# Two stacked depthwise convolutions: second convolution's statistics interleaved with evictions, its crossed halves moved sooner, and one normalized copy moved from ScalarE to GpSimd

## The chip, the cores and the metric

The kernel runs on one core of a Trainium2 chip. The core has four engines that compute, each with its own instruction queue that is worked off in order: TensorE (PE, matmuls into PSUM), VectorE (DVE), ScalarE (ACT) and GpSimd (POOL, which does not touch PSUM here). A fifth queue, SyncE (SP), issues DMAs and waits for semaphores. The metric is the device time of one execution in microseconds (us); lower is better.

## The reference

The input x is fp32 of shape (4, 96, 128, 128): 4 batches, 96 channels, images of 128x128.

```python
def _gn(v, G=32, eps=1e-05):          # 32 groups of 3 channels
    g = v.reshape(B_, G, C_ // G, H_, W_)
    m = jnp.mean(g, axis=(2, 3, 4), keepdims=True)
    s = jnp.var(g, axis=(2, 3, 4), keepdims=True)
    return ((g - m) / jnp.sqrt(s + eps)).reshape(v.shape)

x = x + _L0_conv_ref(_gn(x), w1, w3, w5, alpha)   # alpha0*x + depthwise 1x1, 3x3, 5x5, weighted by alpha
x = x + _L1_conv_ref(_gn(x), w, b)                # one 3x3 kernel for all channels, plus a bias
```

So there are two steps of the same form: normalize each group of 3 channels over its own image, convolve each channel by itself, add to x. The first convolution is one 5x5 kernel per channel; the second is a 3x3 kernel that all channels share.

## The kernel before, in words

**Units.** The 96 channels are cut into 16 units of 6 channels: one group of 3 channels lives on partitions 0 to 63, another on 64 to 127. An image's 128 rows are two halves of 64 rows (`e`, 0 or 1), one row per partition. In the code and here X is the first normalization and convolution, Y the second; b is the batch (0 to 3), c the channel in the group (0 to 2). `xt` holds x in place, from load to store.

**Convolution.** A convolution over the rows is a matmul with a banded 64x64 matrix, one per column tap, in fp16 with a high part (`gn_hi`) and a low part (`gn_lo`) of the normalized x. Four matmuls cover a channel: for half 0 ("plain") the result lies on the partitions of its own group, for half 1 ("crossed") on the partitions of the other group. The rows across the border of the two image halves come by a small detour: after `gn_lo` of all four batches is there, `edges_out` (L210 to L225) writes border rows to DRAM (`edge_scratch`), `edges_in` (L227 to L239) reads them back, shifted, as `halo`, and `edge` (L410) adds them by 4 more matmuls per channel. Only `edge` ends a channel's sum: its matmuls raise `conv_done`.

**What each engine does for a unit.** ACT normalizes each batch twice: an fp32 copy `gn_f` (L552) and the fp16 `gn_hi` (L553). POOL subtracts, `gn_lo = gn_f - gn_hi` (`low_part`, L868). PE convolves. For X, DVE adds all of PSUM to `xt` (`evacuate`, L698: one 128-partition instruction for the plain half, two 64-partition ones for the crossed). For Y, DVE adds the plain halves; ACT copies the crossed halves to `cross` (`cross_over`, L562, two instructions per channel) and POOL adds those to `xt` (`cross_add`, L877). DVE takes the statistics (L642, two instructions per batch), of X from the loaded x, of Y from x after the first convolution. Two small matmuls (`mean_product` L440, `var_product` L447) sum them over partitions; between them DVE works on the deviations (`deviations`), behind them DVE and one square root on ACT (L531) make scale and shift (`affine`). One such round serves X of one unit and Y of an earlier one.

**The pipeline.** Everything runs in periods j. In period j PE convolves X of unit j, then Y of unit j-2. ACT, released by the scale and shift of round j+2, normalizes X of unit j+1 and Y of unit j-1 for the next period, and moves the crossed halves of Y of unit j-2 in between; its third crossed half comes at the head of the next period. In program order ACT does, per period: square root, cross 2 of the unit before, X b0 to b3, Y b0 to b2, cross 0, Y b3, cross 1. POOL follows the same order. DVE does: plain half 1 of the old Y, deviations, plain half 2, affine, X statistics of unit j+2 (three batches), nine evictions of X, X statistics of the last batch, eight Y statistics, plain half 0 of Y. PSUM has one place per channel and half, shared by X and Y: PE may start X of the next unit's channel c only when DVE and ACT have emptied Y's channel c.

**The DMA queue.** SP issues nearly all DMAs in one order, and blocks at each wait. Per period j (the loop over `PERIODS`): `edges_out` of Y of unit j-2 (L221, L224; after its `gn_lo`), the bands of unit j+1 (L304), in even periods the saving of kernel windows (L285), `edges_in` of Y (L238; after the edges landed), two batches of loads (odd periods, L251) or stores (even periods, L264), `edges_out` of X of unit j+1 (L216, L217), the third batch, `edges_in` of X, the fourth batch.

Of the kernel before, what the change touches and what calls it, by code (L numbers as in the profile page):

```python
# [5 lines left out]
def preact_conv_stack(nc: bass.Bass, x: bass.AP, w1: bass.AP, w3: bass.AP, w5: bass.AP, alpha: bass.AP,  # L6
# [9 lines left out]
    ALU = mybir.AluOpType  # L16
# [3 lines left out]
    NB, C, H, W = x.shape  # L20
# [33 lines left out]
    with ctx:  # L54
# [38 lines left out]
        xt = sb("xt", [P, NX, NB, 2, CG, 2, W])  # L93
        gn_f = sb("gn_f", [P, 2 * NF, CG, 2, W])
        gn = [sb(f"gn{s}", [P, 2, 2, 2, NB, CG, WP], fp16) for s in "XY"]
# [55 lines left out]
        f_done = [sem(f"f_done{s}") for s in "XY"]  # L151
        lo_split_done = [sem(f"lo_split_done{s}") for s in "XY"]
        lo_done = [sem(f"lo_done{s}") for s in "XY"]
        NORM_OPS = 8
# [26 lines left out]
        def f_slot(s, i, b):  # L181

            if split(s, i):
                return (NF * s + b) % (2 * NF)
            return NF * s + (NB * i + b) % NF

        def crossed(i, c):
# [183 lines left out]
        def _(pe):  # L371
# [107 lines left out]
            for i in range(PERIODS):  # L479
# [21 lines left out]
                elif i < NU:  # L501
                    conv(X, i, 0, None, i + 2 if i > 2 else None)
                    conv(X, i, 1)
                    edge(X, i, 0)
                    edge(X, i, 1)
                    conv(X, i, 2)
                    edge(X, i, 2)
# [12 lines left out]
        def _(act):  # L520
# [12 lines left out]
            def normalize(s, i, batches=range(NB), both=True):  # L533
# [8 lines left out]
                for b in batches:  # L542
# [3 lines left out]
                    if both:  # L546
                        if k >= NF:
                            act.wait_ge(lo_done[s], k - NF + 1)
                        if i == 1 - s:
                            act.wait_ge(lo_done[X], NB)  # L550
                            act.wait_ge(lo_split_done[X], 2)
                        nc.scalar.activation(gn_f[:, f_slot(s, i, b), :, :, :], src, ACT.Identity, **by)  # L552
                    nc.scalar.activation(gn_hi[s][:, i % 2, :, b, :, PAD:PAD + W].rearrange("p e c w -> p c e w"), src,  # L553
# [37 lines left out]
            for j in range(2, NU + 1):  # L591
# [4 lines left out]
                if j + 1 < NU:  # L596
                    normalize(X, j + 1)
                    normalize(Y, j - 1, (0, 1, 2))
                    cross_over(y, 0)
                    normalize(Y, j - 1, (3,))  # L600
                    cross_over(y, 1)
                else:
                    normalize(Y, j - 1, both=j < NU)
                    cross_over(y, 0)
                    cross_over(y, 1)
# [12 lines left out]
        def _(dve):  # L618
# [42 lines left out]
            def affine(n):  # L661
# [13 lines left out]
                for s in (X, Y):  # L675
                    last = unit_of(s, n - 2)
                    if last is not None:
                        dve.wait_ge(hi_done[s], NB * (last + 1))
                nc.vector.scalar_tensor_tensor(out=g_mul[:, n % 2, :], in0=newton[:, :], scalar=1.5 * G_SCALE, in1=r0,
                                               op0=ALU.add, op1=ALU.mult).then_inc(norm_step, 1)  # L680
# [61 lines left out]

            def y_stats(i):
                dve.wait_ge(evac_done[X], CG * (i + 1))
                for b in range(NB):
                    st = stats_of(Y, i, b)
                st.then_inc(stats_done, 1)

# [66 lines left out]
            for i in range(3, PERIODS):  # L815
                y = i - LAG
                evacuate(Y, y - 1, 1)
                if i <= NU:
# [11 lines left out]
                if i < NU:  # L830
                    for c in range(CG):
                        evacuate(X, i, c)
                    if i + 2 < NU:
                        x_stats(i + 2, NB - 1)
                    y_stats(i)
                evacuate(Y, y, 0)
            evacuate(Y, LAST, 1)
            evacuate(Y, LAST, 2)

        @block.gpsimd  # L840
        def _(pool):
# [19 lines left out]
            def low_part(s, i, batches=range(NB)):  # L861
# [3 lines left out]
                for b in batches:  # L865
                    k = NB * i + b
                    pool.wait_ge(hi_done[s], k + 1)
                    nc.gpsimd.tensor_tensor(gn_lo[s][:, i % 2, :, b, :, PAD:PAD + W].rearrange("p e c w -> p c e w"),  # L868
# [86 lines left out]
```

## Time and profile before

| | |
|---|---|
| time, median of 2 runs | 421.59 us (420.02 and 423.17) |
| the profiled execution | 419.77 us, its span 418.0 us |
| mean granted TensorE clock | 0.914 |
| busy, share of the span | PE 76%, DVE 76%, ACT 73%, POOL 63% |
| DMA | 70.01 MB, 167 GB/s on average |

No engine is busy all the time, so the time is set by waits from engine to engine. The page's chain of waits is the first thing to read; then the timeline of one period, engine by engine, where a bracket at a row's end gives the time that the engine sat idle before it and what released it.

### The profile page before, as it was taken

The page shows a single profiled execution, that of the slowest core. Times are in us where ns is not written, and L with a number is a line of the kernel's source. Part 1 is how long each engine was busy: PE and PEld are TensorE (multiplying, and loading weights), DVE is VectorE, ACT ScalarE, POOL GpSimd, SP SyncE. Part 2 cuts the span into 40 slices and gives each one's busy share as a digit, 9 for nine tenths or more (in the row PEclk, how much of TensorE's full clock was granted, in tenths as well). Part 3 has the DMA queues.
Part 4 walks back from the last instruction along what each step waited for, and adds up shares of the span by engine and source line. Part 5 has one row for each costly group of instructions (what it writes and reads, how often), then busy time and mean ns, then how long its engine had stood idle before and what let it go on. Part 6 is the DMA issues. An engine that isn't in the chain of part 4 may idle for free.

```text
span 418.0 us, 12579 instructions
## 1 busy us (share of the span) xinstructions
PE 317.0 (76%) x5206; PEld 277.1 (66%) x5206; DVE 318.5 (76%) x688; ACT 304.0 (73%) x372; POOL 261.8 (63%) x206
## 2 busy tenths in 40 slices
PE   2491585853979797979787898979788779898440
PEld 2371373742979797978676778977767669896330
DVE  7872899981797989897979596978889686689620
ACT  1307247079987999998999797969898969966320
POOL 6415055048785878786878585858686858855601
PEclk9998596995899999989999898989999999999685
DMA  7579489201597669667997679766977617701965
GB/s 154 159 183 227 133 185 187 76 3 44 137 213 166 190 194 233 182 167 208 202 220 196 190 175 225 183 187 187 219 175 194 191 56 209 195 23 36 272 172 151
DMA packets 113213, 70.01 MB, mean 167 GB/s; under 512 B 4732, under 2 KB 110084, under 8 KB 113156
## 3 DMA queue, kind: packets, MB, share of 16 engines
q1 hardware_dynamic: 106464, 65.90, 61.9%
q10 hardware_dynamic: 6692, 3.30, 3.3%
q8 instruction: 41, 0.67, 0.7%
q14 instruction: 16, 0.13, 0.1%
HBM read 41.10 MB, written 28.09 MB: 166 GB/s over the span
## 4 chain that ended last, share of the span: by engine, by line
DVE 31%; SPq 28%; DMA 14%; PE 9%; ACT 7%; issue 5%; ACTq 2%; POOL 1%; POOLq 0%; DVEq 0%
DVE xt L698 15%; DVE stats L642 11%; PE ps L378 9%; SPq L238 5%; SPq L264 5%; DMA edge_scratch<-gnX 4%; DMA xt<-in_x_dram 4%; SPq L251 3%; SPq L304 3%; SPq L216 3%; ACT gn_f L552 3%; SPq L224 2%; SPq L221 2%; DMA haloX<-edge_scratch 2%; ACT gnX L553 2%
## 5 line engine op out<-in xcount | busy, mean ns | idle before, releaser
L378 PE MATMUL ps<-gnX,band 64*64 64x512 f16 x2880 | 188.9, 409 | 42.7 <-DVE xt L698 31.0
L378 PEld LDWEIGHTS ps<-gnX,band 64*64 64x64 f16 x2880 | 165.6, 189 | 60.4 <-issue 52.7
L698 DVE SCALAR_TENSOR_TENSOR xt<-ps,unscale,xt 128x512 f32<-128x512 f32 (+1 forms) x194 | 143.6, 748 | 40.4 <-PE ps L378 37.9
L642 DVE BATCH_NORM_STATS2 stats<-xt 128x6 f32<-128x384 f32 x256 | 121.2, 546 | 11.9 <-DMA xt<-in_x_dram 11.2
L868 POOL TENSOR_TENSOR gnX<-gn_f,gnX 128x768 f16<-128x768 f32 x60 | 92.6, 1543 | 58.7 <-ACT gnX L553 58.7
L552 ACT ACTIVATE gn_f<-xt,g_add,g_mul 128x768 f32<-128x768 f32 x120 | 122.1, 1017 | 4.9 <-DVE g_add L682 4.3
L378 PE MATMUL ps<-gnY,band 64*64 64x512 f16 x1728 | 107.0, 387 | 6.7 <-DVE xt L698 6.7
L868 POOL TENSOR_TENSOR gnY<-gn_f,gnY 128x768 f16<-128x768 f32 x60 | 92.6, 1543 | 31.0 <-ACT gnY L553 31.0
L378 PEld LDWEIGHTS ps<-gnY,band 64*64 64x64 f16 x1728 | 94.1, 187 | 15.0 <-issue 8.3
L877 POOL TENSOR_TENSOR xt<-xt,cross 128x512 f32<-128x512 f32 x47 | 61.5, 1310 | 47.4 <-ACT cross L562 47.3
L562 ACT ACTIVATE cross<-ps,unscale 64x512 f32<-64x512 f32 x94 | 64.2, 683 | 22.4 <-PE ps L378 20.7
L553 ACT ACTIVATE gnX<-xt,g_add,g_mul 128x768 f16<-128x768 f32 x64 | 64.6, 1014 | 1.1 <-DVE g_add L682 1.1
L553 ACT ACTIVATE gnY<-xt,g_add,g_mul 128x768 f16<-128x768 f32 x64 | 64.6, 1014 | 0.0
L531 ACT ACTIVATE std<-var,eps_t 128x8 f32<-128x8 f32 x19 | 5.7, 301 | 70.7 <-DVE var L665 70.7
L378 PE MATMUL ps<-haloX,halo_wX 60*64 60x512 f16 x192 | 20.8, 394 | 6.8 <-DMA haloX<-edge_scratch 6.7
L378 PE MATMUL ps<-haloY,halo_wY 35*64 35x512 f16 x192 | 20.8, 393 | 4.4 <-DMA haloY<-edge_scratch 4.3
L440 PE MATMUL ps_s<-stats,ones_mean 64*64 64x32 f32 x76 | 6.2, 235 | 23.1 <-DVE stats L642 22.2
L440 PEld LDWEIGHTS ps_s<-stats,ones_mean 64*64 64x64 f32 x76 | 6.5, 153 | 25.3 <-issue 16.3
L649 DVE TENSOR_REDUCE ps_s<-ps_s 128x8 f32<-128x32 f32 x19 | 3.8, 198 | 14.8 <-PE ps_s L440 14.8
L378 PEld LDWEIGHTS ps<-haloX,halo_wX 60*64 60x64 f16 x192 | 8.0, 108 | 9.6 <-DMA haloX<-edge_scratch 9.2
L378 PEld LDWEIGHTS ps<-haloY,halo_wY 35*64 35x64 f16 x192 | 8.3, 108 | 8.3 <-DMA haloY<-edge_scratch 6.3
L447 PEld LDWEIGHTS ps_s<-stats,ones_var 64*64 64x64 f32 x76 | 6.9, 166 | 6.2 <-DVE stats L658 4.2
(78 smaller groups left out, 97.2 us busy)
## 6 DMA issues: line engine op xcount, KB each, us to landing
out_dram<-xt SPq DMA_DIRECT2D x56, 384.0 KB, 4.8
xt<-in_x_dram SPq DMA_DIRECT2D x48, 384.0 KB, 6.0
band<-diag_scratch SPq DMA_DIRECT2D x48, 160.0 KB, 2.9
haloX<-edge_scratch SPq DMA_DIRECT2D x32, 185.2 KB
xt<-in_x_dram SPq DMA_DIRECT2D x20, 192.0 KB, 4.6
xt<-in_x_dram ACTq DMA_DIRECT2D x12, 192.0 KB, 5.0
out_dram<-xt SPq DMA_DIRECT2D x12, 192.0 KB, 3.6
haloY<-edge_scratch SPq DMA_DIRECT2D x30, 55.5 KB
```

The costliest lines, as they stand in the source:

```text
L216: eng.dma_start(edge_dram[s][p, g, 0:2, side, :, :].rearrange("h r e -> r h e"), src).then_inc(edges_landed[s], 16)
L238: eng.dma_start(halo[s][R * g:R * g + n, p, :, :, :].rearrange("r b c w -> r (b c w)")[:, 0:EDGE], bass.AP(src.tensor, src.offset + taps[0 ...
L264: eng.dma_start(out[b, c:c + 2 * CG, :, :].rearrange("c (e p) w -> p (c e) w", e=2), xt[HALVES[g], m % NX, b, :, :, :, :].rearrange("p u c ...
L378: mm = nc.tensor.matmul(ps[to, c, half, :], weights(rows, half), moving(rows, half), start=first, stop=last)
L440: nc.tensor.matmul(ps_s[rows, 0:8 * NB], ones_mean[rows, :], stats[rows, n % 2, :, :, :, :].rearrange("h s b e (d t) -> h (s b e d) t", d= ...
L552: nc.scalar.activation(gn_f[:, f_slot(s, i, b), :, :, :], src, ACT.Identity, **by)
L553: nc.scalar.activation(gn_hi[s][:, i % 2, :, b, :, PAD:PAD + W].rearrange("p e c w -> p c e w"), src, ACT.Identity, **by).then_inc(hi_done ...
L562: cr = nc.scalar.activation(cross[to, c, :, :].rearrange("p b w -> p (b w)"), ps[frm, c, 1, :], ACT.Identity, scale=unscale[frm, NU * CG:N ...
L642: st = nc.vector.bn_stats(stats[:, q_of(at, i) % 2, at, b, e, :], flat[:, SUB * e:SUB * (e + 1)])
L698: ev = nc.vector.scalar_tensor_tensor(out=here, in0=ps[frm, c, half, :].rearrange("h (b w) -> h b w", b=NB), scalar=unscale[rows, at:at + ...
L868: nc.gpsimd.tensor_tensor(gn_lo[s][:, i % 2, :, b, :, PAD:PAD + W].rearrange("p e c w -> p c e w"), gn_f[:, f_slot(s, i, b), :, :, :], gn_ ...
L877: nc.gpsimd.tensor_tensor(here, here, cross[:, c, :, :], ALU.add).then_inc(cross_added, 1)
```

## The change

Five edits belong together.

1. ACT's order: after Y b0 of unit j-1 comes cross 0 of unit j-2, then Y b1, cross 1, and Y b2 and b3 last (before: cross 0 after b2, cross 1 after b3).
2. For the last batch of Y of units 1 to 14 (`by_pool`) ACT no longer makes the fp32 copy; POOL computes it from `xt` by a `tensor_scalar` just ahead of its `low_part` of that batch, into a fifth buffer of `gn_f`. 14 instructions move.
3. DVE evicts Y's plain half 0 ahead of the Y statistics and plain half 1 between those of batches 0, 1 and 2, 3 (before: half 0 behind all of them, half 1 at the head of the next period).
4. PE's mean product comes at the 13th of the 15 groups of matmuls of X's channel 0 (before: the second) and the variance product at the eighth of channel 1 (before: the eighth of channel 0), from unit 3 on.
5. DVE waits also for POOL's copy before it overwrites the scale (`f_last_done`).

```diff
@@ -91,7 +91,7 @@
         xt = sb("xt", [P, NX, NB, 2, CG, 2, W])
-        gn_f = sb("gn_f", [P, 2 * NF, CG, 2, W])
+        gn_f = sb("gn_f", [P, 2 * NF + 1, CG, 2, W])
         gn = [sb(f"gn{s}", [P, 2, 2, 2, NB, CG, WP], fp16) for s in "XY"]
@@ -150,6 +150,7 @@
         lo_split_done = [sem(f"lo_split_done{s}") for s in "XY"]
+        f_last_done = sem("f_last_done")
         lo_done = [sem(f"lo_done{s}") for s in "XY"]
@@ -182,7 +183,13 @@
                 return (NF * s + b) % (2 * NF)
+            if by_pool(s, i, b):
+                return 2 * NF
             return NF * s + (NB * i + b) % NF
+
+        def by_pool(s, i, b):
+
+            return s == Y and 1 <= i < LAST and b == NB - 1
@@ -499,8 +506,8 @@
                 elif i < NU:
-                    conv(X, i, 0, None, i + 2 if i > 2 else None)
-                    conv(X, i, 1)
+                    conv(X, i, 0, None, i + 2 if i > 2 else None, 12, None)
+                    conv(X, i, 1, None, i + 2 if i > 2 else None, None, 7)
                     edge(X, i, 0)
@@ -544,12 +551,13 @@
                     if both:
-                        if k >= NF:
+                        if k >= NF and not by_pool(s, i, b):
                             act.wait_ge(lo_done[s], k - NF + 1)
...
                             act.wait_ge(lo_split_done[X], 2)
-                        nc.scalar.activation(gn_f[:, f_slot(s, i, b), :, :, :], src, ACT.Identity, **by)
+                        if not by_pool(s, i, b):
+                            nc.scalar.activation(gn_f[:, f_slot(s, i, b), :, :, :], src, ACT.Identity, **by)
                     nc.scalar.activation(gn_hi[s][:, i % 2, :, b, :, PAD:PAD + W].rearrange("p e c w -> p c e w"), src,
@@ -595,10 +603,11 @@
                     normalize(X, j + 1)
-                    normalize(Y, j - 1, (0, 1, 2))
+                    normalize(Y, j - 1, (0,))
                     cross_over(y, 0)
-                    normalize(Y, j - 1, (3,))
+                    normalize(Y, j - 1, (1,))
                     cross_over(y, 1)
+                    normalize(Y, j - 1, (2, 3))
                 else:
@@ -676,6 +685,8 @@
                         dve.wait_ge(hi_done[s], NB * (last + 1))
+                        if by_pool(s, last, NB - 1):
+                            dve.wait_ge(f_last_done, last)
                 nc.vector.scalar_tensor_tensor(out=g_mul[:, n % 2, :], in0=newton[:, :], scalar=1.5 * G_SCALE, in1=r0,
@@ -740,11 +751,12 @@
-            def y_stats(i):
+            def y_stats(i, batches=range(NB)):
                 dve.wait_ge(evac_done[X], CG * (i + 1))
-                for b in range(NB):
+                for b in batches:
                     st = stats_of(Y, i, b)
-                st.then_inc(stats_done, 1)
+                if b == NB - 1:
+                    st.then_inc(stats_done, 1)
@@ -814,7 +826,8 @@
                 y = i - LAG
-                evacuate(Y, y - 1, 1)
+                if i == LAG + 1 or i > NU:
+                    evacuate(Y, y - 1, 1)
                 if i <= NU:
@@ -832,8 +845,11 @@
                         x_stats(i + 2, NB - 1)
-                    y_stats(i)
                 evacuate(Y, y, 0)
+                if i < NU:
+                    y_stats(i, (0, 1))
+                    evacuate(Y, y, 1)
+                    y_stats(i, (2, 3))
             evacuate(Y, LAST, 1)
@@ -864,6 +880,14 @@
                     k = NB * i + b
+                    if by_pool(s, i, b):
+                        n = q_of(s, i)
+                        pool.wait_ge(affine_ready, n + 1)
+                        pool.wait_ge(lo_done[s], k)
+                        nc.gpsimd.tensor_scalar(gn_f[:, f_slot(s, i, b), :, :, :], x_of(i)[:, b, :, :, :],
+                                                g_mul[:, n % 2, NB + b:NB + b + 1], g_add[:, n % 2, NB + b:NB + b + 1],
+                                                ALU.mult, ALU.add).then_inc(f_last_done, 1)
+                        pool.wait_ge(f_last_done, i)
                     pool.wait_ge(hi_done[s], k + 1)
...
                                             gn_f[:, f_slot(s, i, b), :, :, :],

```

ACT, one iteration of its loop before the change, from the last copies of X on (`gn_f` with `gnY` is one batch of Y, `cross` one channel's crossed half):

```order
L552 ACTIVATE gn_f<-xt,g_add,g_mul 128x768
L553 ACTIVATE gnY<-xt,g_add,g_mul 128x3x2x128
L552 ACTIVATE gn_f<-xt,g_add,g_mul 128x768
L553 ACTIVATE gnY<-xt,g_add,g_mul 128x3x2x128
L552 ACTIVATE gn_f<-xt,g_add,g_mul 128x768
L553 ACTIVATE gnY<-xt,g_add,g_mul 128x3x2x128
L562 ACTIVATE cross<-ps,unscale 64x512 x2
L552 ACTIVATE gn_f<-xt,g_add,g_mul 128x768
L553 ACTIVATE gnY<-xt,g_add,g_mul 128x3x2x128
L562 ACTIVATE cross<-ps,unscale 64x512 x2
L531 ACTIVATE std<-var,eps_t 128x8
```

The same stretch of ACT's queue with the change:

```order
L560 ACTIVATE gn_f<-xt,g_add,g_mul 128x768
L561 ACTIVATE gnY<-xt,g_add,g_mul 128x3x2x128
L570 ACTIVATE cross<-ps,unscale 64x512 x2
L560 ACTIVATE gn_f<-xt,g_add,g_mul 128x768
L561 ACTIVATE gnY<-xt,g_add,g_mul 128x3x2x128
L570 ACTIVATE cross<-ps,unscale 64x512 x2
L560 ACTIVATE gn_f<-xt,g_add,g_mul 128x768
L561 ACTIVATE gnY<-xt,g_add,g_mul 128x3x2x128 x2
L538 ACTIVATE std<-var,eps_t 128x8
```

One batch of Y stands ahead of the first crossed half instead of three, so three batches now stand behind it, and one `gn_f` is gone.

POOL, one period with the change, from the X batches on:

```order
L892 TENSOR_TENSOR gnX<-gn_f,gnX 128x3x2x128 x4
L892 TENSOR_TENSOR gnY<-gn_f,gnY 128x3x2x128 x3
L901 TENSOR_TENSOR xt<-xt,cross 128x4x128
L887 TENSOR_SCALAR gn_f<-xt,g_mul,g_add 128x768
L892 TENSOR_TENSOR gnY<-gn_f,gnY 128x3x2x128
L901 TENSOR_TENSOR xt<-xt,cross 128x4x128 x2
```

Before, the row of L887 was not there; the rest of POOL's order is the same.

DVE with the change, from the last X evictions of a period to the mean's first instruction of the next:

```order
L709 SCALAR_TENSOR_TENSOR xt<-ps,unscale,xt 64x4x128 x2
L651 BN_STATS stats<-xt 128x6 x2
L709 SCALAR_TENSOR_TENSOR xt<-ps,unscale,xt 128x4x128
L651 BN_STATS stats<-xt 128x6 x4
L709 SCALAR_TENSOR_TENSOR xt<-ps,unscale,xt 128x4x128
L651 BN_STATS stats<-xt 128x6 x4
L658 TENSOR_REDUCE ps_s<-ps_s 128x8
```

Before, ten statistics stood in one run, followed by the two evictions of Y's plain halves.

## Rows read from the trace of the kernel before

**Rows 1.** The page's chain that ended last, by engine.

```profile
DVE 31%; SPq 28%; DMA 14%; PE 9%; ACT 7%; issue 5%; ACTq 2%; POOL 1%; POOLq 0%; DVEq 0%
```

**Rows 2.** Waits of the whole run: waiter and releaser, total us, times, longest.

```profile
PE ps L378 <- DVE xt L698: 37.7, 16, 5.9
```

**Rows 3.** Timeline of DVE at a period's end: start, length, instruction, count.

```profile
223.86 4.22 DVE L642 BATCH_NORM_STATS2 stats<-xt 128x6 f32<-128x384 f32 x9
228.00 1.39 DVE L698 SCALAR_TENSOR_TENSOR xt<-ps,unscale,xt 128x512 f32<-128x512 f32 x2
```

**Rows 4.** Timeline of SP: where it starts each period (first edges of Y).

```profile
192.55 1.54 SPq L221 DMA_DIRECT2D edge_scratch<-gnY  x1
...
214.31 0.59 SPq L221 DMA_DIRECT2D edge_scratch<-gnY  x1
...
237.09 1.08 SPq L221 DMA_DIRECT2D edge_scratch<-gnY  x1
...
281.43 0.98 SPq L221 DMA_DIRECT2D edge_scratch<-gnY  x1
```

**Rows 5.** Timeline of PE: first edge matmuls of Y, periods 4, 7, 8, 13, 15.

```profile
139.90 0.38 PE L378 MATMUL ps<-haloY,halo_wY 35*64 35x512 f16 x2
...
202.23 0.11 PEld L378 LDWEIGHTS ps<-haloY,halo_wY 35*64 35x64 f16 x4 [0.33 <-DMA haloY<-edge_scratch]
...
224.28 0.41 PE L378 MATMUL ps<-haloY,halo_wY 35*64 35x512 f16 x4 [0.24 <-DMA haloY<-edge_scratch]
...
335.41 0.41 PE L378 MATMUL ps<-haloY,halo_wY 35*64 35x512 f16 x4
...
374.22 0.38 PE L378 MATMUL ps<-haloY,halo_wY 35*64 35x512 f16 x2
```

**Rows 6.** Timeline of ACT in period 8: cross 0, Y b3, cross 1.

```profile
224.81 1.38 ACT L562 ACTIVATE cross<-ps,unscale 64x512 f32<-64x512 f32 x2 [0.37 <-PE ps L378]
226.22 1.03 ACT L552 ACTIVATE gn_f<-xt,g_add,g_mul 128x768 f32<-128x768 f32 x1
227.15 1.01 ACT L553 ACTIVATE gnY<-xt,g_add,g_mul 128x768 f16<-128x768 f32 x1
228.19 1.38 ACT L562 ACTIVATE cross<-ps,unscale 64x512 f32<-64x512 f32 x2
```

**Rows 7.** Timeline of POOL in period 8: low part of Y b3, a crossed half's addition.

```profile
228.31 1.54 POOL L868 TENSOR_TENSOR gnY<-gn_f,gnY 128x768 f16<-128x768 f32 x1 [0.76 <-ACT gnY L553]
229.81 1.27 POOL L877 TENSOR_TENSOR xt<-xt,cross 128x512 f32<-128x512 f32 x1
```

**Rows 8.** POOL's groups by shape, first 45 us: busy us, mean ns of one.

```profile
L910 POOL TENSOR_SCALAR k_unscale<-k_pow 97x64 bf16<-97x64 f32 x1 | 0.4, 375 | 0.1
...
L849 POOL CAST identb<-ident 97x97 bf16<-97x97 f16 x1 | 0.3, 268 | 0.1
L896 POOL TENSOR_SCALAR k_rest<-k_b,k_inv 97x1 f32<-97x1 f32 x1 | 0.3, 266 | 0.0
...
L898 POOL CAST pick_y<-k_rest 97x1 f16<-97x1 f32 x1 | 0.2, 189 | 0.1
```

**Rows 9.** Timeline of ACT, PE and SP as periods 2 and 3 meet.

```profile
94.59 1.01 ACT L553 ACTIVATE gnY<-xt,g_add,g_mul 128x768 f16<-128x768 f32 x1
...
99.31 1.38 ACT L562 ACTIVATE cross<-ps,unscale 64x512 f32<-64x512 f32 x2
...
100.83 0.70 PE L378 MATMUL ps<-gnX,band 64*64 64x512 f16 x4 [9.61 <-ACT cross L562]
...
104.30 0.55 SPq L221 DMA_DIRECT2D edge_scratch<-gnY  x1
...
108.55 1.59 SPq L238 DMA_DIRECT2D haloY<-edge_scratch  x2
```

**Rows 10.** Timeline of SP in period 8: halo of Y issued.

```profile
220.26 1.88 SPq L238 DMA_DIRECT2D haloY<-edge_scratch  x2
```

**Rows 11.** Timeline of PE: mean product of the last round.

```profile
378.71 0.25 PE L440 MATMUL ps_s<-stats,ones_mean 64*64 64x32 f32 x2 [1.39 <-DVE stats L642]
```

## The prediction

> **What bounds the kernel now.** I read the chain of waits first: after DVE, which has 31%, the largest share is SP's queue with 28%, and DMAs have 14% [rows 1]. So a good part of the time is the serial order of SP's DMAs, not arithmetic. Then the list of waits: PE waited 16 times for a DVE eviction, 37.7 us in all [rows 2]. That is what the change goes for, and the timeline shows why PE waits: nine statistics stand ahead of the two evictions of Y's plain halves [rows 3]. Then I read where SP starts a period, that is where it sends off Y's first edges, A for short. From 192.55 to 281.43 are four periods, 22.2 us each [rows 4]; in this stretch SP issues almost without a pause. Last, when PE gets to the first edge matmul of Y (C for short): from 139.90 to 335.41 are nine periods of 21.72 [rows 5]. In two of the rows PE had waited for Y's halo (0.33 and 0.24 us): the halo of Y is already only just in time. The reader should carry two things from this: SP's order sets the pace in the middle, and whatever delays Y's halo reaches PE at once.
>
> **A new loop.** Only the edge matmuls complete a channel, so cross 0 on ACT has to wait for C: in period 8 ACT idled 0.37 us for it and began 0.53 after C [rows 5, 6]. Before, three batches of Y were normalized ahead of cross 0, one behind. Now three stand behind. ACT works in order, so the low parts of the next Y wait for C; SP's edges of the next Y wait for all four low parts; the next C waits for that halo. This is a loop of one period, and its length bounds the period from below. In links:
>
> - C to cross 0: 0.53. Cross 0 to b1: 226.22 - 224.81 = 1.41. b1's two copies: 228.19 - 226.22 = 1.97. Cross 1: 1.41. b2: 0.93 to the start of its second copy, which lasts 1.01. Together 7.26 [rows 6].
> - POOL: 0.15 from the end of ACT's copy (227.15 + 1.01) to the start of the low part; 1.50 to the next instruction; the addition of cross 0, 1.27, which keeps its place ahead of b3 [rows 7]; then F, the new fp32 copy; then b3's low part, 1.54. Together 4.46 + F. SP follows after some 0.03.
> - A to the next C: 214.31 to 224.28 is 9.97 in an even period and 192.55 to 202.23 is 9.68 in an odd one, where edge issues were slow (1.54 us for the first) [rows 4, 5]. With quick issues an odd period needs less: 108.55 - 104.30 = 4.25 to the halo's issue [rows 9], and 224.28 - 220.26 = 4.02 from there to the matmul [rows 5, 10], 8.27.
>
> So the loop is 11.75 + F, plus 9.97 (even) or 8.27 to 9.68 (odd).
>
> **F.** No POOL instruction of this shape ran before. From below: a one-input CAST grew from 189 ns for 1 column to 268 for 97, 0.82 ns a column, 0.82 us for 768. From above: a TENSOR_SCALAR of 64 columns took 375 ns, one of a single column 266, 1.73 ns a column, 1.59 us [rows 8]; the two-input low part of the same size is at 1.54 [rows 7]. I take the middle, 1.2, since the operation is that of the dear row, but its other form is unlike (one broadcast input there). The Trainium skill, GPSIMD Engine Reference, section Engine selection, calls a one-input operation on this engine "roughly line-rate"; worked out from the 1.2 GHz that the same page gives that is an estimate of 0.64 us for 768 columns plus the fixed part. By that F would be near the lower end and the sum some 4 us less; no row here shows it.
>
> With F = 1.2 the loop is 22.92 in even periods and 21.22 to 22.63 in odd ones; the mean lies between 22.07 and 22.78, and I take 22.4 against 21.72 before. The same comparison on one period: 224.28 + 12.95 = 237.2, and SP got to A at 237.09 [rows 4, 5]. The cushion that Y's low part had is used up to the last tenth.
>
> **Part by part.**
>
> - Head. Cross 0 of period 2 moves from 99.31 to behind b0's copy, 94.59 + 1.01, so 3.7 earlier, and PE, which had waited 9.61 for it at 100.83, starts X of unit 3 that much earlier [rows 9]. But Y's low part now ends 6.73 + 4.46 + 1.2 = 12.4 after cross 0, at 108.0, where SP sent its edges at 104.30 [rows 9]. With 8.27 the C of period 3 is 116.3 and that of period 4, 22.92 on, 139.2: only 0.7 before 139.90.
> - Middle, periods 4 to 13: 9 x (22.4 - 21.72) = +6.1. The C of period 13 is at 340.8 (+5.4).
> - Tail, periods 14 and 15. No loads are left, issues are quick: 2 x (12.95 + 8.27) = 42.4 against 374.22 - 335.41 = 38.8 [rows 5], +3.6.
> - Last statistics. Eviction, four statistics of 0.47 (4.22 / 9), eviction of 0.75 and four more [rows 3] now follow C: 0.54 + 0.77 + 1.88 + 0.77 + 1.88 + 0.14 = 6.0, against 378.71 - 374.22 = 4.5 before [rows 5, 11]: +1.5. From there on the program is the same.
> - At nothing: the eviction moved ahead and ACT's lost copy. The first lets PE start X sooner, but then it stands before X's edges or Y's edges and waits for SP. The second shortens ACT by 0.93 a period, and ACT now idles longer at cross 0: it was 0.37 early with four more copies ahead of it [rows 6], so it is some 4 us early without them. This also hides the mean product, which comes 6.0 after C instead of about 5; were the cover gone, it would be on the path with that 1 us a period.
> - The wait at the mean product: behind it in PE's queue stand X's channels 1 and 2. The statistics end when PE gets there (about 2.9 us after X's start), so I set nothing. DVE's wait for POOL's copy concerns a copy of two periods earlier: nothing.
>
> Sum: -0.7 + 6.1 + 3.6 + 1.5 = +10.5 on the profiled execution's 419.8, 430.3. The two timed runs have their median 1.8 above that execution; I add half of it: **431**.
>
> **Rivals.**
>
> 1. *Not slower: SP's own pace hides the loop.* The loop counts only if it exceeds 21.72, that is if F plus the mean way from A to C exceeds 9.97. With quick issues that way is (8.27 + 9.97) / 2 = 9.12, so F decides at 0.85. With F = 0.82: C of period 4 at 138.4 (-1.5), the middle as before, tail 2 x 20.84 - 38.8 = +2.9, end +1.5: 422.7. For it: a queue that waits more drains, so odd periods could well be quick. Against it: the rows' odd periods behind stores are at 9.68. By the line rate that the Trainium skill names for one input (above), the change would come out here.
> 2. *Dear copy, slow issues.* F = 1.59 and 9.68: 23.02 and 23.31, mean 23.17. Period 4 unchanged, middle 9 x 1.45 = +13.0, tail +4.4, end +1.5: 438.7. For it speaks the one TENSOR_SCALAR row.
> 3. *Faster: the eviction was the bound and no loop takes its place.* The head's 3.7 stay, the tail's two periods lose 2.4 each (37.7 / 16), the end costs 1.5: 412.8. It needs F plus the way from A to C under some 8.2, and the quickest way alone is 8.27.
>
> That the change would not do what it says is excluded by the order of ACT, POOL and DVE shown above.
>
> **Numbers.** A measurement of this kernel tells about 2% from no change, so the bar stands at 430.0. The forecast's own span, 427 to 435, gets 0.47, a good half of it above the bar; rival 1 (421 to 427) 0.27; rival 2 (435 to 440) 0.20; rival 3 0.06, half of it beyond 2%. Slower 0.27 + 0.20 = 0.47, faster 0.03, the rest 0.50. The range that leaves out rival 3 and the ends of the others is 420 to 439.
>
> **What would show it.** Right: ACT idles some 2 to 4 us ahead of cross 0 in nearly every period, released by PE; SP waits at Y's first edges for POOL's low part; PE waits for Y's halo ahead of C, in periods 14 and 15 most; PE's waits for DVE ahead of X shrink to a few us in all; C's spacing is 22 to 23. The new POOL row gives F. Wrong: if C's spacing falls under 21.7, the way from A to C is shorter than I read it, or SP does not stand in it as I think; if it rises while SP never waits for POOL, the round of mean and variance has become the bound instead.

## The result, and the profile after

The change makes the kernel slower: 442.42 us, median of 11 runs (435.09 to 445.60), beside 420.42 for the kernel before (median of 10, 417.76 to 424.92); the ratio is 1.039, 95% interval 1.033 to 1.046. The ratio compares undisturbed runs alone, which lie at some 437 us for the changed kernel; the profiled execution, 442.73 us with a span of 440.9, is one of the longer ones, so some 5 to 6 us in its trace are not the change's.

The forecast was 431, within 420 to 439. The 437 lie in that range, the median of 442.42 does not. The direction was that of the sum (+10.5); the size was about +16 by the ratio, +22 by the medians.

The chain of waits of the changed kernel, by engine; SP had 28% and POOL 1% [rows 1]:

```profile
SPq 22%; PE 16%; DVE 15%; ACT 14%; DMA 13%; POOL 9%; issue 8%; ACTq 2%; POOLq 0%; DVEq 0%
```

The list of waits of the whole run (waiter and releaser, total us, times, longest), and below it SP's own:

```profile
PE ps L385 <- DMA haloX<-edge_scratch: 34.3, 11, 4.4
ACT cross L570 <- PE ps L385: 34.2, 12, 14.7
PE ps_s L447 <- DVE stats L651: 27.4, 13, 11.2
ACT gn_f L560 <- POOL gnX L892: 26.7, 12, 3.1
...
PE ps L385 <- DVE xt L709: 13.3, 5, 5.8
...
PE ps L385 <- DMA haloY<-edge_scratch: 10.8, 4, 3.4
```

```profile
SPq L228 <- POOL gnY L892: 24.0, 13, 4.5
```

What the change went for is there: PE's wait for DVE's evictions fell from 37.7 us in 16 times [rows 2] to 13.3 in 5. In its place stand waits for X's halo (34.3 in 11), and the wait of SP for POOL's low part of Y. The next three views are one turn of the loop that the prediction described, periods 7 to 9. PE (C is the first row of 211.22, then 233.89, then 258.01):

```profile
211.22 0.39 PE L385 MATMUL ps<-haloY,halo_wY 35*64 35x512 f16 x4
...
223.62 3.46 PE L385 MATMUL ps<-gnX,band 64*64 64x512 f16 x60
...
233.89 0.41 PE L385 MATMUL ps<-haloY,halo_wY 35*64 35x512 f16 x4 [2.60 <-DMA haloY<-edge_scratch]
...
248.40 0.63 PE L385 MATMUL ps<-haloX,halo_wX 60*64 60x512 f16 x8 [4.20 <-DMA haloX<-edge_scratch]
248.86 5.12 PE L385 MATMUL ps<-gnX,band 64*64 64x512 f16 x60
...
258.01 0.39 PE L385 MATMUL ps<-haloY,halo_wY 35*64 35x512 f16 x4
```

POOL, from b2's low part to b3's, with the new fp32 copy (L887); in the kernel before b3's low part ran straight behind ACT's copy [rows 7]:

```profile
218.54 1.54 POOL L892 TENSOR_TENSOR gnY<-gn_f,gnY 128x768 f16<-128x768 f32 x1 [1.84 <-ACT gnY L561]
220.04 1.28 POOL L901 TENSOR_TENSOR xt<-xt,cross 128x512 f32<-128x512 f32 x1
221.31 0.98 POOL L887 TENSOR_SCALAR gn_f<-xt,g_mul,g_add 128x768 f32<-128x768 f32 x1
222.37 1.54 POOL L892 TENSOR_TENSOR gnY<-gn_f,gnY 128x768 f16<-128x768 f32 x1
```

SP behind it, to the halo of X that PE waited for at 248.40:

```profile
223.94 0.59 SPq L228 DMA_DIRECT2D edge_scratch<-gnY  x1
...
229.93 1.89 SPq L245 DMA_DIRECT2D haloY<-edge_scratch  x2
231.91 4.62 SPq L271 DMA_DIRECT2D out_dram<-xt  x4
236.62 1.36 SPq L223 DMA_DIRECT2D edge_scratch<-gnX  x1
...
242.48 2.77 SPq L245 DMA_DIRECT2D haloX<-edge_scratch  x2
```

From C of 211.22 to A at 223.94 are 12.72; the links of the prediction with the measured F of 0.98 give 11.75 + 0.98 = 12.73. From A to the next C, 233.89, are 9.95 (forecast 9.97). That period came out to 0.02 us. The next did not: behind the same late A at 223.94, SP issues without a pause the bands, the saving, Y's halo and the stores, then X's edges at 236.62 and X's halo at 242.48, and PE stands 4.20 us for it. From A 223.94 to C 258.01 are 34.07, where the same links give 9.97 + 12.73 + 8.27 to 9.68, that is 30.97 to 32.38. So in this turn the loop closes not over one period through Y's halo, but over two through SP's queue and **X's** halo.

Over the nine periods from C of period 4 to C of period 13, the way from C to A took 12.71 to 12.99 eight times and 13.50 once, as forecast. The way from A to C took 8.33 to 11.22, 10.30 on average, where the forecast had some 9.45; and it was long not only in odd periods (in periods 6 and 12 it took 10.97 and 10.52).

Behind the idle time of 4.20 us PE was slower too. The table by stretch (length, busy us and matrix instructions, granted clock, DMA share, GB/s) has the same 60 matmuls once at 1.00 of the full clock (2.4 GHz) and once, behind 4.19 us without an instruction, at a mean of 0.67, between the two levels:

```profile
223.62:227.08 3.46, 3.46 (x68) 1.00 0.65 146
...
244.21:248.40 4.19, 0.00 (x0) 1.00 0.92 263
248.86:253.98 5.12, 5.12 (x68) 0.67 0.59 177
```

The 60 matmuls took 5.12 - 3.46 = 1.66 more. This did not follow every such wait: behind one of 3.92 us, up to 340.34, they took 3.46 again.

The sum by stretches, on the profiled runs. Period 4, 13 and 15 in the changed kernel:

```profile
139.84 0.39 PE L385 MATMUL ps<-haloY,halo_wY 35*64 35x512 f16 x4
...
348.44 0.41 PE L385 MATMUL ps<-haloY,halo_wY 35*64 35x512 f16 x4
...
394.45 0.38 PE L385 MATMUL ps<-haloY,halo_wY 35*64 35x512 f16 x4
```

| term | forecast | measured, against [rows 5] |
|---|---|---|
| to C of period 4 | -0.7 | 139.84 - 139.90 = -0.1 |
| middle, 9 periods | +6.1 (22.4 each) | 208.60 - 195.51 = +13.1 (23.18 each) |
| tail, C of period 13 to 15 | +3.6 | 46.0 - 38.8 = +7.2 |
| behind it, to the span's end | +1.5 | 46.45 - 43.78 = +2.7 |
| sum | +10.5 | +22.9 = 440.9 - 418.0 |

By the ratio the change is worth +16, so the measured terms are upper sizes; which of them holds the difference stays open.

### The profile page after: what moved, and what is told of

It reads as the page before. It is cut to its first block, busy times and chain, and to the rows that moved or that the text cites. A ratio compares the mean times of both kernels' runs of the same rounds, so it can differ in the third digit from the quotient of the medians.

```text
span 440.9 us, 12621 instructions
## 1 busy us (share of the span) xinstructions
PE 328.3 (74%) x5206; PEld 260.6 (59%) x5206; DVE 319.3 (72%) x688; ACT 293.9 (67%) x358; POOL 273.4 (62%) x220
## 4 chain that ended last, share of the span: by engine, by line
SPq 22%; PE 16%; DVE 15%; ACT 14%; DMA 13%; POOL 9%; issue 8%; ACTq 2%; POOLq 0%; DVEq 0%
PE ps L385 15%; DVE stats L651 6%; SPq L271 6%; POOL gnY L892 6%; DMA haloX<-edge_scratch 5%; DVE xt L709 5%; ACT gn_f L560 4%; ACT cross L570 4%; ACT gnY L561 4%; DMA xt<-in_x_dram 3%; SPq L245 3%; SPq L311 3%; DMA haloY<-edge_scratch 2%; SPq L223 2%; SPq L292 2%
## 5 line engine op out<-in xcount | busy, mean ns | idle before, releaser
L385 PE MATMUL ps<-gnX,band 64*64 64x512 f16 x2880 | 191.6, 414 | 14.0 <-DVE xt L709 5.9
L385 PEld LDWEIGHTS ps<-gnX,band 64*64 64x64 f16 x2880 | 153.5, 190 | 44.9 <-issue 34.4
L560 ACT ACTIVATE gn_f<-xt,g_add,g_mul 128x768 f32<-128x768 f32 x106 | 108.2, 1021 | 34.2 <-POOL gnX L892 26.7
L651 DVE BATCH_NORM_STATS2 stats<-xt 128x6 f32<-128x384 f32 x256 | 123.1, 546 | 9.6 <-DMA xt<-in_x_dram 9.0
L385 PE MATMUL ps<-gnY,band 64*64 64x512 f16 x1728 | 109.4, 400 | 7.3 <-DVE xt L709 7.3
L385 PEld LDWEIGHTS ps<-gnY,band 64*64 64x64 f16 x1728 | 87.9, 188 | 24.9 <-issue 12.6
L385 PE MATMUL ps<-haloX,halo_wX 60*64 60x512 f16 x192 | 20.0, 454 | 34.3 <-DMA haloX<-edge_scratch 34.3
L385 PEld LDWEIGHTS ps<-haloX,halo_wX 60*64 60x64 f16 x192 | 5.8, 115 | 39.5 <-DMA haloX<-edge_scratch 38.8
L447 PE MATMUL ps_s<-stats,ones_mean 64*64 64x32 f32 x76 | 6.2, 238 | 28.5 <-DVE stats L651 27.4
L447 PEld LDWEIGHTS ps_s<-stats,ones_mean 64*64 64x64 f32 x76 | 4.8, 147 | 35.2 <-issue 26.4
L385 PE MATMUL ps<-haloY,halo_wY 35*64 35x512 f16 x192 | 17.3, 397 | 10.8 <-DMA haloY<-edge_scratch 10.8
L385 PEld LDWEIGHTS ps<-haloY,halo_wY 35*64 35x64 f16 x192 | 5.9, 107 | 15.2 <-DMA haloY<-edge_scratch 12.9
L674 DVE TENSOR_REDUCE var<-ps_s 128x8 f32<-128x64 f32 x19 | 4.3, 224 | 14.1 <-PE ps_s L454 14.1
```

The costliest lines, as they stand in the source:

```text
L385: mm = nc.tensor.matmul(ps[to, c, half, :], weights(rows, half), moving(rows, half), start=first, stop=last)
L447: nc.tensor.matmul(ps_s[rows, 0:8 * NB], ones_mean[rows, :], stats[rows, n % 2, :, :, :, :].rearrange("h s b e (d t) -> h (s b e d) t", d= ...
L651: st = nc.vector.bn_stats(stats[:, q_of(at, i) % 2, at, b, e, :], flat[:, SUB * e:SUB * (e + 1)])
```

## Experiments

All ratios are against the kernel before, on the same chip. In the table "order" is ACT's new order (edit 1), "copy" POOL's fp32 copy (2, with its wait, 5), "evictions" DVE's interleaved order (3), "late products" PE's later mean and variance (4).

| kernel | order | copy | evictions | late products | time, us | ratio (95%) |
|---|---|---|---|---|---|---|
| changed | x | x | x | x | 442.42 | 1.039 (1.033 to 1.046) |
| e1 | | x | x | x | 443.66 | 1.051 (1.041 to 1.060) |
| e2 | x | | | | 426.88 | 1.013 (1.003 to 1.022) |
| e3 | | x | | | 421.59 | 1.000 (0.996 to 1.005) |
| e4 | | | x | x | 441.83 | 1.052 (1.042 to 1.061) |
| e6 | | | | x | 446.60 | 1.063 (1.054 to 1.071) |
| e7 | | | x | | 422.64 | 1.001 (0.995 to 1.006) |
| e8 | x | x | x | | 435.01 | 1.030 (1.021 to 1.038) |
| e9 | x | x, low parts first | x | x | 429.62 | 1.019 (1.011 to 1.027) |
| e11 | x | x, low parts first | x | | 426.29 | 1.013 (1.005 to 1.022) |

### One edit undone, or one alone: e1 to e4

e1 is the changed kernel with ACT's old order:

```diff
-normalize(Y, j - 1, (0,));  cross_over(y, 0)
-normalize(Y, j - 1, (1,));  cross_over(y, 1)
-normalize(Y, j - 1, (2, 3))
+normalize(Y, j - 1, (0, 1, 2)); cross_over(y, 0)
+normalize(Y, j - 1, (3,));      cross_over(y, 1)
```

> The changed kernel with ACT's old order alone (Y b0 to b2, cross 0, b3, cross 1); the copy on POOL, the interleaved evictions and the later mean stay. Theory (the loop through cross 0): the low part of Y's last batch no longer waits behind three batches, from edge matmul (C) to SP's first edges of Y (A) it is some 6 us instead of 12.7, the loop is gone and SP's own pace is left: 415 to 424 us. Rival 1 (POOL's copy and the backlog that it leaves there are the cause): 430 or more. Rival 2 (the mean and variance 2.5 us later are the cause): 430 or more.

Measured 443.66: a clear miss. With the loop through ACT's order gone the time did not fall at all, since a loop through the late products took its place, of the kind that e4 and e6 show below. Two of the waits:

```profile
DVE ps_s L657 <- PE ps_s L447: 63.0, 18, 12.3
...
PE ps L385 <- ACT cross L570: 41.9, 13, 9.6
```

In e1's chain one cross 0 follows the other after 23.59 us (215.49 to 239.08), and SP's queue has 2% of it.

e2 is the kernel before with the same five lines the other way round, and nothing else.

> The kernel before with ACT's new order alone; ACT makes all fp32 copies, evictions and mean as before. Theory (loop): C to A is about 11.7 us, one less than with the copy on POOL, so most of the loss is there: 427 to 436 us. Rivals 1 and 2 (copy on POOL; later mean): 416 to 423, since neither is in it.

Measured 426.88, just under the theory's range. The new order alone costs 1.3 in 100, a third of the loss and not most of it. X's halo begins to be late (its waits in the two lists grew from 6.7 us to 18.2), which agrees with the two-period loop but carries little by itself: in e3, which is not slower, they are 13.6.

e3 is the kernel before with the copy alone (`by_pool` and POOL's `tensor_scalar`).

> The kernel before with the copy of Y's last batch on POOL alone. Theory (loop): C to A grows from about 5 to 6 us, far from what SP waits for: 415 to 423 us. Rival 1 (POOL's copy and its backlog are the cause): 428 or more.

Measured 421.59, no change; F was 0.98 here too.

e4 is the kernel before with DVE's and PE's edits, and no copy by POOL:

```diff
-conv(X, i, 0, None, i + 2 if i > 2 else None)
-conv(X, i, 1)
+conv(X, i, 0, None, i + 2 if i > 2 else None, 12, None)
+conv(X, i, 1, None, i + 2 if i > 2 else None, None, 7)
 ...
+evacuate(Y, y, 0)
 if i < NU:
-    y_stats(i)
-evacuate(Y, y, 0)
+    y_stats(i, (0, 1)); evacuate(Y, y, 1); y_stats(i, (2, 3))
```

> The kernel before with DVE's interleaved evictions and PE's later mean and variance alone; ACT's order and its fp32 copies as before. Theory (loop): nothing of the loop is in it; PE starts X up to 2 us sooner but waits for SP's halo in the middle, the tail gains a little: 413 to 422 us. Rival 2 (the later mean is the cause): 428 or more.

Measured 441.83: the second miss, and the larger surprise, since this pair contains no part of the loop that the prediction had counted. SP's queue is at 2% of its chain. The chain in order of time (start, us, what) shows another loop:

```profile
213.54 0.69 ACT cross L570
...
215.06 4.56 PE ps L385 x48
219.62 0.05 PE ps_s L447 x3
219.67 2.36 PE ps L385 x37
222.03 0.14 PE ps_s L454 x3
...
222.77 0.68 ACT cross L570
...
237.19 0.68 ACT cross L570
```

Cross 0 on ACT lets PE start X (215.06); 48 matmuls pass before the mean product (L447) and 37 more before the variance product (L454); the square root on ACT follows, then cross 2, four batches of X and three of Y, and the next cross 0 at 237.19, 23.65 after the first. DVE waited for the mean 62.5 us in all.

### Which half of the pair: e6 and e7

e6 is the kernel before with PE's two `conv` lines of e4 alone.

> The kernel before with TensorE's later statistics products alone (the mean product at the 12th of 15 groups of the first channel's taps, the variance product at the 7th of the second channel's). VectorE's order, ScalarE's order and the copies stay as before. Theory, from the chain of the run with the evictions alone: ScalarE's cross over 0 of one unit starts X's convolution, which issues the mean, the variance follows, its root on ScalarE starts the copies of the next unit, and behind these stands the next cross over 0; with the late products this loop is 23.65 us long, where before it had some 5 us less and lay under the period of 21.8. By it the late products alone give 430 to 442 us, ScalarE idles some 4 us a period for the variance. Rival: the late products cost only together with VectorE's new order (statistics that end later): 417 to 426 us.

e7 is e4 without them, DVE's order alone.

> VectorE's new order alone (plain halves evicted between statistics), with TensorE's products at their old places and no other edit. By the theory of the late products: 415 to 428 us, since the mean goes out as soon as VectorE's statistics end, some 2 to 3.5 us sooner than in the run with both, although TensorE then stands at the first group until they end. By the rival that VectorE's order is the cost: 435 to 445, as with both.

e6 took 446.60, e7 422.64. **The later products alone cost 6.3 in 100, more than the whole change; the evictions alone cost and gain nothing.** e6 came out above its range, and by a variant of the loop, through DVE. Its chain:

```profile
210.78 4.70 DVE stats L642 x10
215.47 0.66 DVE xt L698
...
216.38 4.44 PE ps L378 x39
...
220.91 2.34 PE ps L378 x38
223.25 0.14 PE ps_s L447 x3
...
234.62 4.70 DVE stats L642 x10
```

DVE's last eviction lets PE start X; the deviations and the affine step stand next in DVE's queue, so DVE sits idle until PE has passed the group where the product now stands, and everything else that DVE has to do (nine evictions of X, statistics of X and Y) comes after. 234.62 - 210.78 = 23.84 a period, against 21.72.

e7 shows where the removed wait went. Two of PE's waits in its profiled execution (425.32 us):

```profile
PE ps_s L447 <- DVE stats L650: 47.5, 16, 8.7
...
PE ps L385 <- DVE xt L708: 11.1, 4, 4.4
```

PE waits less for the eviction, and as often, 16 times, for the statistics, which the eviction only moved behind itself. DVE has the same work in front of the same product.

### In the changed kernel: e8, e9, e11

e8 is the changed kernel with PE's two old `conv` lines.

> The changed kernel with TensorE's products at their old places. There X's convolution starts at 213.87 and the statistics end at 216.8, so TensorE would stand 2.9 us at its second group, and the mean goes out when it did. If the late products are the cost in the changed kernel too: 420 to 430. If the loop of Y's edges and X's halos is (TensorE waits 2.6 us a period for Y's halos and 1.7 to 4.2 for X's, which takes up the 2.9): 436 to 446, as the changed kernel within 1 in 100.

Measured 435.01, ratio 1.030 against 1.039, between the two cases; the intervals overlap, so the late products are worth 0 to 2 in 100 here, not 6. What covers them is ACT's new order: e1 differs from the changed kernel in that order alone, and PE's wait for cross 0 is 41.9 us in e1 and 5.9 in the changed kernel. In e4's loop six copies of Y lie between X's last copy and cross 0 (231.64 to 237.0 in its chain), in the changed kernel two. By the lengths in e4's chain that makes the loop some 3.7 us shorter (four copies of 0.92), some 20 in place of 23.65.

e8 also tells what X's halo is worth. Three of PE's waits there:

```profile
PE ps_s L447 <- DVE stats L651: 54.4, 16, 10.5
...
PE ps L385 <- DMA haloY<-edge_scratch: 8.1, 8, 3.1
...
PE ps L385 <- DMA haloX<-edge_scratch: 2.0, 1, 2.0
```

The wait for X's halo is all but gone, PE stands at the statistics instead (27.4 us in the changed kernel), and the kernel is still 3 in 100 slower than before. C to A takes 12.75 to 12.99 here too, with SP waiting 24.7 us in 14 times for POOL's low part; A to C takes 9.94 on average. So the first half of the loop is as the prediction had it. For the second half X's halo is not the only way: in one turn of e8's chain C at 229.39 is followed by DVE's evictions and statistics, the mean product at 235.17 and then PE's own work without a wait up to C of 251.35, and two periods take 46.02 (229.39 to 275.41), where they took 46.79 with the wait for X's halo.

e9 takes the copy and cross add 0 out of the way to Y's edges; in it `low_part` also makes the fp32 copy of b3 first, ahead of b0's low part:

```diff
-low_part(Y, j - 1, (0, 1, 2)); cross_add(y, 0); low_part(Y, j - 1, (3,))
+low_part(Y, j - 1); cross_add(y, 0)
```

> The changed kernel with POOL's fp32 copy at the start of Y's low parts and all four low parts ahead of cross add 0. It takes the copy (0.98 us) and the cross add (1.27) out of the way from cross over 1 to Y's edges, so SyncE's first edge of Y leaves some 2.3 us sooner after TensorE's edge matmuls (10.5 us in place of 12.7). If the loop through Y's edges and X's halos paces the changed kernel (46.8 us for two periods): 2 to 4.5 us less for two periods, 420 to 432 us, and the waits for X's halo fall to under 20 us in all. If the loop of the late products is the next bound, the gain stops near 23.2 to 23.6 a period: 434 to 443. If neither the place nor the order of the copy matters: 437 to 443.

Measured 429.62, ratio 1.019, its interval apart from the changed kernel's. So the way through POOL to SP's edges of Y does pace the changed kernel: two instructions of 0.98 and 1.28 us there are worth some 8 us in all. SP's wait for POOL's low part fell to 8.8 us (from 24.0), and C to A to 10.40 to 10.87 in the odd periods (12.33 to 12.90 in the even ones). Two periods now take 44.54 (C 203.93 to 248.47), where they took 46.79 (211.22 to 258.01): the loop over two periods is shorter by what left it. The waits for X's halo, expected under 20, stayed at 31.2; that part of the expectation failed. ACT's wait for POOL's low parts of X fell as well, from 26.7 us to 14.9; what that alone is worth e9 does not separate.

e11 is e9 with PE's old lines.

> The run with Y's low parts first, and TensorE's products at their old places besides; what is left of the change is ScalarE's new order, VectorE's new order and POOL's copy. If the late products cost in the changed kernel what their removal gave there (435.0 against 437 to 442): 422 to 428, and with both causes taken away no more than 1.5 in 100 is left over before. If X's halo, fed by SyncE, is the only bound left: 427 to 433, no change.

Measured 426.29, ratio 1.013, as e2. PE's waits for X's halo were 7.7 us here. With the low parts moved and the late products undone, the changed kernel is left with what ACT's order alone costs. The steps 1.039, 1.019, 1.013 account for it, the last within the uncertainty.

### Is it SP's order that paces the kernel before? e10, e12, e14

All three start from e3 and look for something faster.

e12 moves X's edges and halos up in SP's order:

```diff
-in_and_out(j, (0, 1));  edges_out(sp, X, j + 1);  in_and_out(j, (2,))
+in_and_out(j, (0,) if j % 2 else ());  edges_out(sp, X, j + 1);  in_and_out(j, (1,) if j % 2 else (0,))
 edges_in(sp, X, j + 1)
-in_and_out(j, (3,))
+in_and_out(j, (2, 3) if j % 2 else (1, 2, 3))
```

> The kernel before with POOL's copy, and SyncE's order alone changed: X's edges and halos ahead of one or two of the four loads or stores that stood before them (odd periods one of 1.45 us, even periods two of 1.3). SyncE's sum of issues stays. If X's halo arrival sets the pace of before: 1.4 to 2.6 us sooner a period for X's edge matmuls, 405 to 416 us. If SyncE's sum of work, in whatever order, does: 417 to 424, the wait only moves to Y's edges. If the later loads hold up VectorE's statistics: 422 to 430, with more than the 7 us of waits for x that are there now.

Measured 422.08, ratio 0.997 (0.990 to 1.003): no change. The waits for X's halo (13.6 us in e3) are gone from the list, and these two have grown, from 35.3 and 6.6 in e3:

```profile
PE ps L385 <- DVE xt L708: 44.1, 18, 5.9
...
DVE stats L650 <- DMA xt<-in_x_dram: 29.6, 8, 7.2
```

The time fits the second and the third case, and the sign of the third, waits for x, is there. So e12 does not tell what X's halo alone is worth: the move that brought it forward held loads of x back.

e10 issues the bands from ACT's queue ahead of cross 0, with all of Y's batches ahead of it too (`normalize(Y, j - 1)`, `load_band(act, j + 1)`, `cross_over(y, 0)`), and POOL's four low parts of Y ahead of cross add 0.

> The kernel before with POOL's fp32 copy of Y's last batch, ScalarE normalizing all four batches of Y ahead of cross over 0 (the 0.93 us that the copy frees takes the fourth), POOL making all four low parts ahead of cross add 0, and the three band transfers of a period (1.87 us of issue) issued from ScalarE's queue, where it stands idle for cross over 0 (3.77 us), in place of SyncE's. Theory that SyncE's serial queue paces the kernel before (22 us a period, X's halos issued late): SyncE loses 1.87 us a period, X's halos come up to that much sooner, and where TensorE's 3.6 us wait for them shrinks its clock stays higher: 19.9 to 21.2 a period in the middle in place of 21.7, 403 to 416 us. If VectorE's and TensorE's own work sets the pace (before: TensorE waited for VectorE's evictions 16 times): 418 to 424. If ScalarE, at some 20.7 us of work a period with the issues, becomes the bound: 415 to 428, with the wait of TensorE for cross over 0 back.

Measured 452.11, 7.2 in 100 slower: the bands came too late. From the list of waits of the profiled execution (462.15 us):

```profile
PE ps L385 <- DMA band<-diag_scratch: 59.9, 12, 8.1
```

e14 issues them some 10 us sooner, and moves only stores behind X's halo:

```diff
+normalize(X, j + 1, (0, 1))
+load_band(act, j + 1)
+normalize(X, j + 1, (2, 3))
 ...
-in_and_out(j, (0, 1));  edges_out(sp, X, j + 1);  in_and_out(j, (2,))
+in_and_out(j, (0, 1) if j % 2 else ());  edges_out(sp, X, j + 1);  in_and_out(j, (2,) if j % 2 else (0,))
```

> The kernel before with POOL's copy, the three band transfers of a period issued from ScalarE's queue behind the second batch of X (some 10 us sooner than in the run with them ahead of cross over 0, where TensorE waited 59.9 us for bands that landed late), and in even periods SyncE's edges and halos of X ahead of three of the four stores; loads keep their places, since in the run with both moved VectorE waited 29.6 us for x. Theory that SyncE's queue, through X's halos, paces the kernel before: 1.87 us a period off SyncE and no transfer late, TensorE's waits for X's halo near nothing, 403 to 416 us. Rival: TensorE's wait for VectorE's evictions (44 us in the run with X's halos first, beside 38 in the kernel before) holds the pace whatever SyncE does: 416 to 424, the waits for halos gone and those for VectorE at 45 us or more. If the bands contend with other transfers where they are issued now: over 424.

Measured 430.38, ratio 1.022 (1.013 to 1.031), as the third case said. Two pieces of its chain:

```profile
256.72 4.61 DMA edge_scratch<-gnX
...
262.21 7.45 DMA haloX<-edge_scratch
```

The same piece in the chain of the kernel before, where bands and halos leave from one queue:

```profile
212.01 3.86 DMA haloX<-edge_scratch
```

SP began to send X's halo at 261.35, and it took 7.45 us to land, where before it took 3.86. ACT's queue had sent bands from 259.73 on, and loads of x were under way; which of them held the halo up was not separated.

Nor did SP win the time of the bands. They had stood between sending Y's edges and fetching Y's halo, and SP now waits there for the edges to land. Before, and in e14:

```profile
SPq L238 <- DMA edge_scratch<-gnY: 2.8, 3, 1.1
```

```profile
SPq L245 <- DMA edge_scratch<-gnY: 32.5, 14, 4.6
```

In e10 it is 29.9 us in 14 times. Three band issues are 1.87 us a period, some 24 us in the 13 periods that moved them, so what left SP's queue came back as a wait. The Trainium skill, DMA: Bandwidth & Descriptors, section Rules for kernel authors, says that spreading transfers over issuing engines only saves issue time, since all run on the same 16 engines; the trace agrees in that nothing landed sooner: a band took 4.8 us to land from ACT's queue in e14, 2.8 from SP's in e3 (medians). The issue time that it speaks of was no gain here either, as SP's wait shows. No kernel run here is faster than the one before.

## Why the prediction was right, and where its sum fell short

- **Direction and the new loop**: right. Cross 0 waits for C, three batches stand behind it, SP waits for POOL, all as it said, and the links add up to within 0.02 us in the even period shown. e9 shows that it paces. One of its signs failed: PE waits for Y's halo only four times (10.8 us). And the direction by itself was in part luck: without the loop's edit (e1) the kernel is 5.1 in 100 slower than before all the same, by the late products that the prediction set at nothing.
- **From A to C (8.27 to 9.68 in odd periods, 9.97 in even ones)**: this is the step that failed. It let an odd period be short as soon as issues were quick, though the kernel before has none under 9.69 in periods 7 to 13, and it took Y's halo for the only thing that a late A delays. A late A also delays X's edges behind it in SP's queue, and PE's wait for X's halo makes the way to C longer: 10.30 on average in place of some 9.45, and the term "middle" +13.1 at most in place of +6.1. With that wait gone (e8) it is still 9.94, by the statistics and PE's own work. In the tail it shows again (+7.2 for +3.6; PE waits 2.96 for X's halo in period 15).
- **The clock**: not in the sum at all. In the period shown, the matmuls behind the wait for X's halo took 1.66 us more; behind another such wait they took no more.
- **F**: 1.2 was taken, 0.98 measured, inside the bounds; that alone would make the sum some 3 us less. By the Trainium skill, GPSIMD Engine Reference, section Engine selection, a one-input operation is roughly line-rate, and the estimate from it, 0.64 plus a fixed part, is 0.91 if the 0.27 of a one-column `tensor_scalar` [rows 8] is taken for that part, nearer to what was measured than the value taken. Rival 2's time, 438.7, is close to what came; of its two conditions a slow way from A to C came true, the dear copy did not.
- **Mean later, at nothing**: wrong as a rule, near right here. The prediction put a lost cover at 1 us a period; e4 and e6 lose about 2 (23.65 and 23.84 against 21.72), because a whole round of products, root and copies hangs on it. In the changed kernel ACT's new order covers it to within 2 in 100.
- **Eviction moved ahead, at nothing**: right (e7).
- **Not foreseen**: ACT's fp32 copies of X wait for POOL's low parts of X, 26.7 us in 12 times, since POOL now has Y's last low part, the copy and the adds to finish first. Whether that costs time was not tried by itself: in the period shown ACT then waits for PE at cross 0 all the same.
- **SP's order paces the kernel before**: not shown. e12 took the late halos of X away without any gain, but held loads of x back by the same move; in e10 and e14 SP's shorter list of issues turned into waits for Y's edges. What would move the kernel before stays open.

## What to carry to other kernels

A wait that is removed is worth something only if the work that was waited for goes with it: moved behind the next product, the same statistics were waited for there 16 times again (e7). When a product is put later in a queue, follow the whole round that hangs on it back to where the queue started, on every engine that works in order; two small products, put 44 and 60 matmuls later, cost 6 in 100. And of a queue that serves several consumers, price each one behind a delay, not only the first: here X's halo as well as Y's. Last, an issue that is taken out of a serial queue wins nothing where the queue then waits for what the issue had covered (e10, e14).

## What the runs showed of the hardware

- A `tensor_scalar` on GpSimd, fp32 in and out, 128x768 with a multiplier and an addend per partition, took 0.98 us, the mean of 14.
- Issuing three band transfers from ACT's queue took 1.8 to 3.7 us of that queue beside its activations, which followed one another within 0.1 us of their usual spacing; but the bands landed 4.6 to 4.8 us after issue, where from SP's queue it had been 2.8 (the page's medians in e10, e14 and e3).
